# Tokens of a chunk in the order step by batch, and the fill of TensorE spread differently, in a recurrence with routed experts behind it

## The chip, the cores and the metric

One NeuronCore of a Trainium2 chip. The metric is the device time of one execution in microseconds; the kernel before is given as the median of three runs, and one further execution was profiled.

## The reference

For x of shape (2, 512, 128), two sequences of 512 steps:

```
xp = x @ Wx                                  # (2, 512, 128)
h_t = tanh(xp_t + h_{t-1} @ Wh)              # 512 steps, one after the other; h_0 = cond
logits = h @ Wr + br;  e = argmax(logits)    # 8 experts, one for each token
y = gelu(h @ W1[e] + b1[e]) @ W2[e] + b2[e]  # 128 -> 384 -> 128
out = x + y
```

## The kernel before

The 512 steps are cut into `NCH` = 16 chunks of `C` = 32 steps. A chunk has `N` = 64 tokens, 32 steps for each of `B` = 2 sequences, and features lie on the 128 partitions. The program is written out flat: TensorE, ScalarE and VectorE each have a loop over chunks `c` and steps `s` that issues, for each step, first the recurrence and then a share of the experts' work for the chunk before (`ffn_slot(c - 1, ...)`). The order of work on an engine is the order in which its instructions are written, and semaphores tie the engines together. The only transfers inside the loop are the stores of finished chunks, issued by SyncE.

One step of the recurrence, `step(t, q, s)`, works on two columns, one for each sequence:

- TensorE adds the input projection `xp16` (L518) and `Wh` times the rounded state `head` (L523) into `early`; then it adds three products into `pre`, two with the state's high part `hi` and one with its low part `lo` (all L511). The last one releases `summed`.
- ScalarE takes tanh of `pre` into `state` (L275) and again, rounded to 16 bits, into `head` (L277), and then tanh of `early` into the next step's `hi` (L281).
- VectorE computes `lo` from `state` and `hi` (L367). This operation and the readout of its accumulator appear as two instructions. The next step's last product on TensorE waits for `lo`.

`columns(buf, q, s)` picks a step's two columns. In `pre` and `xp16` they lie 32 elements apart, in `hi` and `lo` (laid out batch by step) too; `early`, `state` and `head` hold two neighbours.

Behind each step TensorE runs `ffn_slot`: at `s` = 0 the router (L582, L583), at `s` = `S_MASK` and the next one the masks of the experts (four matmuls of 64 columns each, L591), then one for the bias, and from `s` = `S_MM` = 7 on the experts' matmuls, `ROOM` = 6 of 64 columns in each step, with four left for step 31. At the steps `S_XP` (`S_XP0` in chunk 0) it projects a quarter of the next chunk's x (L506, `project_x`), which ScalarE copies to `xp16` at `S_XC` (`S_XC0` in chunk 0, L291).

`keep_busy(bank, left)` streams `left` columns through TensorE in matmuls of up to 256 whose result nobody reads (L534). `fill_behind(c, s)` says how many columns, by hand.

After the last step the last chunk's experts run alone: masks (L591), a second copy of the masks for ScalarE (L599, then L296), products of mask and state (L407, L420 on VectorE), the experts' matmuls, gelu (L314), `gm_hi` (L436), and the store.

Of the kernel before, what the change touches and what calls it, by code (L numbers as in the profile page):

```python
# [7 lines left out]
F16 = mybir.dt.float16  # L8
ACT = mybir.ActivationFunctionType

B, T, D = 2, 512, 128
E, H = 8, 384
KB = H // 128
C = 32
N = B * C
NCH = T // C
# [10 lines left out]
LAST = NCH - 1  # L27
S_MASK = 2
# [3 lines left out]
HALF = E // 2  # L32
# [20 lines left out]

QUARTERS = 4
S_XP, S_XC = (9, 15, 21, 27), 29
S_XP0, S_XC0 = (19, 22, 25, 28), 30
S_IDENT = 2
PIECE = 256
PIECES = E * H // PIECE
# [3 lines left out]
def fill_behind(c, s):  # L63

    if c == 0:
        return 320 if s in S_XP0 else 576 if s < C // 2 else 640
    if s < S_MM:
        return (512, 640, 384, 384, 576, 640, 640)[s]
    return 0 if s in S_XP else 256


FILL_ROUTING, FILL_MASKING = 2048, 512
# [9 lines left out]
def build(nc, head_x, head_h, xT, W1, W2, small, bias, out):  # L82
    ctx = ExitStack()
    with ctx:
        def sb(name, shape, dt=F32):
            return ctx.enter_context(nc.sbuf_tensor(name, shape, dt))

        def ps(name, shape, dt=F32):
            return ctx.enter_context(nc.psum_tensor(name, shape, dt))

        def sem(name):
            return ctx.enter_context(nc.semaphore(name))
# [22 lines left out]
        ident16 = sb("ident16", [128, 128], BF16)  # L115
# [4 lines left out]
        h0_up = sb("h0_up", [D, B])  # L120
        xp16 = sb("xp16", [D, 2, N], F16)
        head = sb("head", [D, B], F16)
        hi = sb("hi", [D, 2, B, C], F16)
        lo = sb("lo", [D, 2, B, C], F16)
        extreme = sb("extreme", [128, 1 + KB])
        logit = sb("logit", [N, E])
        top = sb("top", [N, 1])
# [2 lines left out]
        onehot = sb("onehot", [128, 4, 32], BF16)  # L130
# [15 lines left out]
        pre = ps("pre", [128, 2, 512])  # L146
# [47 lines left out]
        mask_copy_made = sem("mask_copy_made")  # L194
        mask_up_ready = sem("mask_up_ready")
# [14 lines left out]
        block = ctx.enter_context(nc.Block())  # L210

        def columns(buf, q, s):
            if buf is pre:
                return pre[:, q, s:s + C + 1:C]
            if buf is xp16:
                return xp16[:, q, s:s + C + 1:C]
            return buf[:, q, :, s]

        def before(q, s):
            return (q, s - 1) if s else (1 - q, C - 1)  # L220
# [8 lines left out]
        def mask_of(c, half):  # L229
            second = z[:, 0, 0:HALF * N] if c < LAST else early_flat  # L230
            return (mask[:, 0:HALF * N], second)[half].rearrange("p (e n) -> p e n", n=N)

        def last_mask_copy(half):
            return (pre[:, 1 - LAST % 2, 0:HALF * N], state_flat)[half].rearrange("p (e n) -> p e n", n=N)
# [130 lines left out]
        def _(dve):  # L365
# [14 lines left out]
                low_part(columns(lo, q, s), state[:, 0, :], columns(hi, q, s), 0).then_inc(lo_ready, 1)  # L380

            def ffn_slot(c, q, s):
                chunk_hi = hi[:, q:q + 1, :, :].rearrange("p o b s -> p o (b s)")
                chunk_lo = lo[:, q:q + 1, :, :].rearrange("p o b s -> p o (b s)")
                if c == 0 and s == 0:
                    dve.wait_ge(br_ready, 1)
                if s == 0:
# [38 lines left out]
                for k in range(KB):  # L426

                    if s == S_GELU[k] + (c == LAST):
                        dve.wait_ge(g_ready, KB * c + k + 1)
                        low_part(g_lo[:, k, :], g[:, k, :], g_hi[:, k, :], 1 + k).then_inc(g_lo_ready, 1)  # L430
                    elif s == S_GELU[k] + (c < LAST):
                        if c == LAST:
                            if k == 0:
                                dve.wait_ge(mask_up_ready, 2 * c + 2)
                            dve.wait_ge(g_hi_ready, KB * c + k + 1)
                        nc.vector.tensor_tensor(gm_hi[:, k, :, :], mask_up[:, :, :],  # L436
                                                g_hi[:, k:k + 1, :].to_broadcast([128, E, N]), ALU.mult)\
                          .then_inc(gm_ready, 1)
                    elif s == S_GELU[k] + 2:
                        dve.wait_ge(g_lo_ready, KB * c + k + 1)  # L440
                        nc.vector.tensor_tensor(gm_lo[:, k, :, :], mask_one[:, :, :],
                                                g_lo[:, k:k + 1, :].to_broadcast([128, E, N]), ALU.mult)\
                          .then_inc(gm_ready, 1)
# [43 lines left out]
            for c in range(1, NCH):  # L487
                q = c % 2
# [12 lines left out]
        def _(pe):  # L501
# [71 lines left out]
            def ffn_slot(c, q, s):  # L573
                if c == 0 and s == 0:
                    pe.wait_ge(wr_cast, 2)
                    pe.wait_ge(wr_split, 1)
                    pe.wait_ge(idents_cast, 2)
                if s == 0:
                    chunk_hi = hi[:, q, :, :].rearrange("p b s -> p (b s)")
                    chunk_lo = lo[:, q, :, :].rearrange("p b s -> p (b s)")  # L580
                    for i in range(2):
                        nc.tensor.matmul(z[0:N, 1, 64:64 + E], chunk_hi, Wr_pair[:, i, :], start=(i == 0), stop=False)  # L582
                    nc.tensor.matmul(z[0:N, 1, 64:64 + E], chunk_lo, Wr_low[:, :], start=False, stop=True)\  # L583
                      .then_inc(logits_made, 1)
                for half in range(2):
                    if s == S_MASK + half:
                        if half == 0:
                            pe.wait_ge(onehot_ready, c + 1)
                        for e in range(HALF):
                            own = onehot[:, 0, half * HALF + e:half * HALF + e + 1]  # L590
                            last = nc.tensor.matmul(mask_of(c, half)[:, e, :], own.to_broadcast([128, 128]),  # L591
                                                    ident16[:, 0:N], start=True, stop=True)
                        last.then_inc(mask_made, 1)
                if c == LAST and s == S_MASK + 2:

                    for half in range(2):
                        for e in range(HALF):
                            own = onehot[:, 0, half * HALF + e:half * HALF + e + 1]
                            last = nc.tensor.matmul(last_mask_copy(half)[:, e, :], own.to_broadcast([128, 128]),  # L599
                                                    ident16[:, 0:N], start=True, stop=True)  # L600
                        last.then_inc(mask_copy_made, 1)
                if s == S_MASK + 2:
                    nc.tensor.matmul(z[:, 1, 128:128 + N], onehot[:, :, :].rearrange("p i e -> p (i e)"),  # L603
                                     ident16[:, 0:N], start=True, stop=True).then_inc(onehotT_made, 1)
                for layer, k, e, part in passes_behind(s):
                    if c == 0 and (layer, k, e, part) == PASSES[0]:
                        pe.wait_ge(w1_split, PIECES)
                        pe.wait_ge(w2_split, PIECES)
                        pe.wait_ge(b_split, 2)
                    ffn_pass(c, layer, k, e, part)  # L610
# [19 lines left out]
            for c in range(1, NCH):  # L630
                q = c % 2
# [61 lines left out]
```

## Time and profile before

| | us |
|---|---|
| median of 3 runs | 343.55 |
| lowest and highest | 342.95, 345.67 |
| the profiled execution | 344.12 |
| its span, first to last instruction | 342.0 |
| TensorE busy (matmuls) | 333.4 |
| ScalarE busy | 214.3 |
| VectorE busy | 170.3 |

The mean granted clock of TensorE over the span is 0.955 of full speed. The busy time of TensorE includes the fill.

### The profile page before, as it was taken

What the parts mean: (1) busy time and instruction counts of PE and PEld (TensorE: products, weight loads), DVE (VectorE), ACT (ScalarE), POOL (GpSimd) and SP (SyncE); (2) the same over time, 40 slices, a digit from 0 to 9 for tenths busy, and PEclk for the clock granted to TensorE, in tenths of its full rate; (3) what the DMA queues carried; (4) which work ended last, traced back from release to release, by engine and by line L of the source; (5) the groups of instructions that cost most, each with busy time, mean ns of one, the idle gap of its engine ahead of it and who ended that gap; (6) DMA issues with size and microseconds to landing.
All of it is one profiled execution on the core that took longest, in us unless ns stands there. A gap on an engine that the chain in (4) does not pass through costs nothing.

```text
span 342.0 us, 15223 instructions
## 1 busy us (share of the span) xinstructions
PE 333.4 (97%) x5931; PEld 268.8 (79%) x5931; DVE 170.3 (50%) x1439; ACT 214.3 (63%) x1713; POOL 1.1 (0%) x15
## 2 busy tenths in 40 slices
PE   5999999999999999999999999999999999999997
PEld 4788878788787887888778888887888787887886
DVE  2774544454454535545354454535545454454545
ACT  5985666566666666666566566656656566566652
POOL 1000000000000000000000000000000000000000
PEclk9967999999999999989999898999989999899989
DMA  7600000000000000000000000000000000000000
GB/s 246 234 2 2 4 6 3 4 7 3 6 5 7 2 2 8 4 6 4 2 6 5 7 2 7 3 4 7 2 7 3 4 7 3 6 3 9 2 2 10
DMA packets 4390, 5.55 MB, mean 16 GB/s; under 512 B 2656, under 2 KB 2912, under 8 KB 4320
## 3 DMA queue, kind: packets, MB, share of 16 engines
q1 hardware_dynamic: 4176, 4.53, 4.1%
q8 instruction: 46, 0.75, 0.9%
q14 instruction: 24, 0.20, 0.2%
q10 hardware_dynamic: 144, 0.07, 0.1%
HBM read 4.07 MB, written 0.52 MB: 13 GB/s over the span
## 4 chain that ended last, share of the span: by engine, by line
PE 97%; issue 1%; DMA 1%; ACT 0%; DVE 0%
PE mask L534 20%; PE early L523 20%; PE pre L511 18%; PE z L560 11%; PE y L570 11%; PE early L518 6%; PE pre L506 4%; PE pre L534 4%; PE mask L591 1%; PE z L591 1%; PE z L582 1%; DMA head_x_sb<-in_head_x_dram 1%; PE z L542 1%; PE z L603 0%; PE pre L613 0%
## 5 line engine op out<-in xcount | busy, mean ns | idle before, releaser
L281 ACT ACTIVATE hi<-early 128x2 f16<-128x2 f32 x511 | 91.2, 179 | 117.9 <-PE early L523 114.9
L367 DVE CUSTOM_DVE_ANT_0 lo<-state,hi 128x2 f16<-128x2 f32 x512 | 85.5, 167 | 156.6 <-ACT state L275 130.1
L534 PE MATMUL mask<-Wh_pair,Wh_low 128*128 128x256 f16 (+2 forms) x577 | 131.9, 281 | 0.0
L511 PE MATMUL pre<-hi,Wh_pair 128*128 128x2 f16 x1022 | 97.9, 165 | 0.0
L518 PE MATMUL early<-xp,ident_up 128*128 128x2 f16 x511 | 91.5, 179 | 0.5 <-ACT xp L291 0.5
L523 PE MATMUL early<-head,Wh_pair 128*128 128x2 f16 x510 | 88.8, 174 | 1.9
L511 PE MATMUL pre<-lo,Wh_low 128*128 128x2 f16 x511 | 90.0, 176 | 0.0
L277 ACT ACTIVATE head<-pre 128x2 f16<-128x2 f32 x511 | 87.2, 171 | 0.0
L275 ACT ACTIVATE state<-pre 128x2 f32<-128x2 f32 x512 | 81.0, 158 | 0.7 <-PE pre L615 0.7
L523 PEld LDWEIGHTS early<-head,Wh_pair 128*128 128x128 f16 x510 | 51.2, 100 | 30.8
L518 PEld LDWEIGHTS early<-xp,ident_up 128*128 128x128 bf16 x511 | 51.4, 101 | 26.2 <-issue 2.7
L511 PEld LDWEIGHTS pre<-hi,Wh_pair 128*128 128x128 f16 x1022 | 63.9, 97 | 0.0
L534 PEld LDWEIGHTS mask<-Wh_pair,Wh_low 128*128 128x128 f16 x577 | 51.5, 101 | 2.8
L570 PE MATMUL y<-gm_hi,W_pair 128*128 128x64 f16 x768 | 52.2, 193 | 0.0
L511 PEld LDWEIGHTS pre<-lo,Wh_low 128*128 128x128 f16 x511 | 49.2, 96 | 0.0
L367 DVE DVE_READ_ACCUMULATOR2_ANT extreme<- 128x1 f32 x560 | 46.4, 83 | 0.0
L560 PE MATMUL z<-hm_hi,W_pair 128*128 128x64 f16 x768 | 44.7, 192 | 0.0
L570 PEld LDWEIGHTS y<-gm_hi,W_pair 128*128 128x128 f16 x768 | 35.0, 98 | 0.0
L560 PEld LDWEIGHTS z<-hm_hi,W_pair 128*128 128x128 f16 x768 | 31.6, 97 | 0.3 <-DVE hm_hi L407 0.2
L560 PE MATMUL z<-hm_lo,W_pair 128*128 128x64 f16 x384 | 28.8, 193 | 0.2 <-DVE hm_lo L420 0.2
L570 PE MATMUL y<-gm_lo,W_pair 128*128 128x64 f16 x384 | 26.3, 192 | 0.0
L436 DVE TENSOR_TENSOR gm_hi<-mask_up,g_hi 128x512 f16<-128x512 f16 x48 | 20.1, 419 | 0.9 <-ACT g_hi L314 0.9
(84 smaller groups left out, 289.3 us busy)
## 6 DMA issues: line engine op xcount, KB each, us to landing
W_sb<-in_W_dram SPq DMA_DIRECT2D x3, 512.0 KB, 6.3
W_sb<-in_W_dram SPq DMA_DIRECT2D x6, 256.0 KB, 7.4
out_dram<-y_sb SPq DMA_DIRECT2D x16, 32.0 KB, 1.5
x_sb<-in_xT_dram SPq DMA_DIRECT2D x1, 480.0 KB, 7.8
b_sb<-in_bias_dram SPq DMA_DIRECT2D x1, 256.0 KB, 7.9
head_x_sb<-in_head_x_dram SPq DMA_DIRECT2D x1, 96.0 KB, 2.4
head_h_sb<-in_head_h_dram ACTq DMA_DIRECT2D x1, 65.0 KB, 2.5
small_sb<-in_small_dram SPq DMA_DIRECT2D x1, 8.0 KB, 7.7
```

The lines of the kernel that those rows point to most:

```text
L275: nc.scalar.activation(state[:, 0, :], columns(pre, q, s), ACT.Tanh, scale=1 / PRE).then_inc(s_ready, 1)
L277: nc.scalar.activation(rounded, columns(pre, q, s), ACT.Tanh, scale=1 / PRE).then_inc(h_ready, 1)
L281: nc.scalar.activation(columns(hi, q, s), early[:, 0, :], ACT.Tanh, scale=1 / PRE).then_inc(e_ready, 1)
L367: return nc.vector.tensor_tensor_reduce(out=out, in0=v, in1=v_hi, scale=UP, scalar=0.0, op0=ALU.subtract, op1=ALU.max, accum_out=extreme[: ...
L436: nc.vector.tensor_tensor(gm_hi[:, k, :, :], mask_up[:, :, :], g_hi[:, k:k + 1, :].to_broadcast([128, E, N]), ALU.mult)\
L506: nc.tensor.matmul(pre[rows, q, own], Wx_up[:, rows], x_of(c)[:, own], start=(i % 2 == 0), stop=True, skip_group_check=True).then_inc(xp_m ...
L511: return nc.tensor.matmul(columns(pre, q, s), weights, state_part, start=False, stop=True, skip_group_check=True)
L518: nc.tensor.matmul(early[:, 0, :], ident_up[:, :], columns(xp16, q, s), start=True, stop=False)
L523: nc.tensor.matmul(early[:, 0, :], Wh_pair[:, 0, :], rounded, start=False, stop=True)\
L534: nc.tensor.matmul(bank[:, 2 * N:2 * N + n], Wh_low[:, :], stream[:, 0:n], start=True, stop=True)
L560: nc.tensor.matmul(z[:, k % 2, 0:N], W1_pair[:, part % 2, own], (hm_hi, hm_lo)[part // 2][:, e, :], start=(e == 0 and part == 0), stop=False)
L570: nc.tensor.matmul(y[:, 0:N], W2_pair[:, part % 2, own], (gm_hi, gm_lo)[part // 2][:, k, e, :], start=(k == 0 and e == 0 and part == 0), s ...
```

## The change

The order of the 64 tokens in a chunk becomes step by batch: the host lays out x accordingly and takes the output back, `hi` and `lo` become [D, 2, C, B], and `columns` gives two neighbours in all four buffers. `fill_behind` gives other numbers: 640 instead of 512 behind step 0, 704 instead of 640 behind steps 1, 5 and 6, 448 instead of 384 behind step 3, 640 instead of 576 behind step 4, 384 instead of 256 behind step 31, and 256 in the last chunk's steps of `S_XP`, which had none. In chunk 0 it gives 704 instead of 640 in the second half and 448 instead of 320 behind the projections, which move to other steps, with the copy of the projection one step later. In the last chunk the second copy of the masks is made half by half, behind each half of the masks, and VectorE no longer waits for `mask_up_ready` ahead of its first `gm_hi`.

```diff
--- before.py
+++ after.py
@@ -53,7 +53,7 @@
 
 QUARTERS = 4
 S_XP, S_XC = (9, 15, 21, 27), 29
-S_XP0, S_XC0 = (19, 22, 25, 28), 30
+S_XP0, S_XC0 = (19, 23, 27, 30), 31
 S_IDENT = 2
 PIECE = 256
 PIECES = E * H // PIECE
@@ -63,10 +63,12 @@
 def fill_behind(c, s):
 
     if c == 0:
-        return 320 if s in S_XP0 else 576 if s < C // 2 else 640
+        return 448 if s in S_XP0 else 576 if s < C // 2 else 704
     if s < S_MM:
-        return (512, 640, 384, 384, 576, 640, 640)[s]
-    return 0 if s in S_XP else 256
+        return (640, 704, 384, 448, 640, 704, 704)[s]
+    if s == C - 1:
+        return 384
+    return 0 if s in S_XP and c < LAST else 256
 
 
 FILL_ROUTING, FILL_MASKING = 2048, 512
@@ -120,8 +122,8 @@
         h0_up = sb("h0_up", [D, B])
         xp16 = sb("xp16", [D, 2, N], F16)
         head = sb("head", [D, B], F16)
-        hi = sb("hi", [D, 2, B, C], F16)
-        lo = sb("lo", [D, 2, B, C], F16)
+        hi = sb("hi", [D, 2, C, B], F16)
+        lo = sb("lo", [D, 2, C, B], F16)
         extreme = sb("extreme", [128, 1 + KB])
         logit = sb("logit", [N, E])
         top = sb("top", [N, 1])
@@ -210,11 +212,9 @@
         block = ctx.enter_context(nc.Block())
 
         def columns(buf, q, s):
-            if buf is pre:
-                return pre[:, q, s:s + C + 1:C]
-            if buf is xp16:
-                return xp16[:, q, s:s + C + 1:C]
-            return buf[:, q, :, s]
+            if buf is pre or buf is xp16:
+                return buf[:, q, s * B:(s + 1) * B]
+            return buf[:, q, s, :]
 
         def before(q, s):
             return (q, s - 1) if s else (1 - q, C - 1)
@@ -380,8 +380,8 @@
                 low_part(columns(lo, q, s), state[:, 0, :], columns(hi, q, s), 0).then_inc(lo_ready, 1)
 
             def ffn_slot(c, q, s):
-                chunk_hi = hi[:, q:q + 1, :, :].rearrange("p o b s -> p o (b s)")
-                chunk_lo = lo[:, q:q + 1, :, :].rearrange("p o b s -> p o (b s)")
+                chunk_hi = hi[:, q:q + 1, :, :].rearrange("p o s b -> p o (s b)")
+                chunk_lo = lo[:, q:q + 1, :, :].rearrange("p o s b -> p o (s b)")
                 if c == 0 and s == 0:
                     dve.wait_ge(br_ready, 1)
                 if s == 0:
@@ -430,8 +430,7 @@
                         low_part(g_lo[:, k, :], g[:, k, :], g_hi[:, k, :], 1 + k).then_inc(g_lo_ready, 1)
                     elif s == S_GELU[k] + (c < LAST):
                         if c == LAST:
-                            if k == 0:
-                                dve.wait_ge(mask_up_ready, 2 * c + 2)
+
                             dve.wait_ge(g_hi_ready, KB * c + k + 1)
                         nc.vector.tensor_tensor(gm_hi[:, k, :, :], mask_up[:, :, :],
                                                 g_hi[:, k:k + 1, :].to_broadcast([128, E, N]), ALU.mult)\
@@ -576,8 +575,8 @@
                     pe.wait_ge(wr_split, 1)
                     pe.wait_ge(idents_cast, 2)
                 if s == 0:
-                    chunk_hi = hi[:, q, :, :].rearrange("p b s -> p (b s)")
-                    chunk_lo = lo[:, q, :, :].rearrange("p b s -> p (b s)")
+                    chunk_hi = hi[:, q, :, :].rearrange("p s b -> p (s b)")
+                    chunk_lo = lo[:, q, :, :].rearrange("p s b -> p (s b)")
                     for i in range(2):
                         nc.tensor.matmul(z[0:N, 1, 64:64 + E], chunk_hi, Wr_pair[:, i, :], start=(i == 0), stop=False)
                     nc.tensor.matmul(z[0:N, 1, 64:64 + E], chunk_lo, Wr_low[:, :], start=False, stop=True)\
@@ -591,14 +590,13 @@
                             last = nc.tensor.matmul(mask_of(c, half)[:, e, :], own.to_broadcast([128, 128]),
                                                     ident16[:, 0:N], start=True, stop=True)
                         last.then_inc(mask_made, 1)
-                if c == LAST and s == S_MASK + 2:
-
-                    for half in range(2):
-                        for e in range(HALF):
-                            own = onehot[:, 0, half * HALF + e:half * HALF + e + 1]
-                            last = nc.tensor.matmul(last_mask_copy(half)[:, e, :], own.to_broadcast([128, 128]),
-                                                    ident16[:, 0:N], start=True, stop=True)
-                        last.then_inc(mask_copy_made, 1)
+                        if c == LAST:
+
+                            for e in range(HALF):
+                                own = onehot[:, 0, half * HALF + e:half * HALF + e + 1]
+                                last = nc.tensor.matmul(last_mask_copy(half)[:, e, :], own.to_broadcast([128, 128]),
+                                                        ident16[:, 0:N], start=True, stop=True)
+                            last.then_inc(mask_copy_made, 1)
                 if s == S_MASK + 2:
                     nc.tensor.matmul(z[:, 1, 128:128 + N], onehot[:, :, :].rearrange("p i e -> p (i e)"),
                                      ident16[:, 0:N], start=True, stop=True).then_inc(onehotT_made, 1)
@@ -661,7 +659,7 @@
     def laid(name, *shape):
         return _np.asarray(inputs[name]).reshape(shape) if shape else _np.asarray(inputs[name])
 
-    x_feature = laid("x", B, NCH, C, D).transpose(3, 1, 0, 2).reshape(D, NCH, N)
+    x_feature = laid("x", B, NCH, C, D).transpose(3, 1, 2, 0).reshape(D, NCH, N)
     bias = _np.zeros((128, H + D), _np.float32)
     small = _np.zeros((D, 2 * E), _np.float32)
     for i in range(2):
@@ -689,4 +687,4 @@
     build(nc, *args, out)
     r = _run(nc, [arrays], core_ids=[0])
     got = r.results[0]["out_0_dram"]
-    return _np.ascontiguousarray(got.reshape(D, NCH, B, C).transpose(2, 1, 3, 0).reshape(B, T, D))
+    return _np.ascontiguousarray(got.reshape(D, NCH, C, B).transpose(3, 1, 2, 0).reshape(B, T, D))
```

## Rows read from the trace of the kernel before

**Rows 1.** Page parts 2 and 4: granted clock in slices, chain that ended last.

```profile
PEclk9967999999999999989999898999989999899989
...
PE 97%; issue 1%; DMA 1%; ACT 0%; DVE 0%
```

**Rows 2.** Before and in chunk 7: length; busy PE, PEld, DVE, ACT, POOL; clock.

```profile
29.97:149.43 119.46, 118.66 (x2163) 95.22 (x2162) 58.22 (x514) 74.77 (x616) 0.00 (x0) 1.00 0.02 4
149.43:152.85 3.42, 3.42 (x52) 2.82 (x50) 2.08 (x17) 2.21 (x17) 0.00 (x0) 0.50 0.06 14
```

**Rows 3.** Stretches between starts of L275: length, ACT busy (count), granted clock.

```profile
127.98:148.35 20.37, 5.05 (x32) 1.00 0.02 5
148.35:168.91 20.56, 5.09 (x32) 0.92 0.02 5
19.32:25.66 6.34, 1.44 (x9) 0.53 0.01 3
25.66:30.54 4.88, 1.14 (x7) 0.56 0.00 0
323.68:327.00 3.32, 0.80 (x5) 0.51 0.00 0
```

**Rows 4.** Timeline, one step at full clock: start us, us, engine, line.

```profile
131.57 0.18 PE L511 MATMUL pre<-lo,Wh_low 128*128 128x2 f16 x1
...
131.61 0.43 PE L534 MATMUL mask<-Wh_pair,Wh_low 128*128 128x256 f16 x3
...
131.89 0.18 PE L518 MATMUL early<-xp,ident_up 128*128 128x2 f16 x1
131.97 0.17 DVE L367 CUSTOM_DVE_ANT_0 lo<-state,hi 128x2 f16<-128x2 f32 x1
...
132.08 0.18 PE L523 MATMUL early<-head,Wh_pair 128*128 128x2 f16 x1
```

**Rows 5.** Timeline of step 0 of chunk 2, full clock.

```profile
46.56 0.39 PE L534 MATMUL mask<-Wh_pair,Wh_low 128*128 128x256 f16 x2
46.67 0.17 DVE L367 CUSTOM_DVE_ANT_0 lo<-state,hi 128x2 f16<-128x2 f32 x1 [0.47 <-ACT state L275]
...
46.79 0.17 PE L518 MATMUL early<-xp,ident_up 128*128 128x2 f16 x1
...
46.90 0.18 PE L511 MATMUL pre<-lo,Wh_low 128*128 128x2 f16 x1
```

**Rows 6.** Timeline of chunk 0, the copy of a projection on ScalarE.

```profile
4.59 0.23 ACT L291 ACTIVATE xp<-pre 128x64 f16<-128x64 f32 x1
```

**Rows 7.** Lines L523 and L511, whole span: ns minimum/median/maximum.

```profile
L523 PE MATMUL early<-head,Wh_pair x510: 163/177/187, 5.6 to 331.7; 128*128 128x2 f16 x170
...
L511 PE MATMUL pre<-lo,Wh_low x511: 165/178/189, 5.1 to 331.9; 128*128 128x2 f16 x171
```

**Rows 8.** Lines L367 (108 to 148 us) and L389 of VectorE, the same columns.

```profile
L367 DVE DVE_READ_ACCUMULATOR2_ANT extreme<- x69: 80/83/85, 108.5 to 148.0; 128x1 f32 x69
L367 DVE CUSTOM_DVE_ANT_0 lo<-state,hi x63: 166/166/169, 108.4 to 147.9; 128x2 f16<-128x2 f32 x63
...
L389 DVE CUSTOM_DVE_ANT_0 logit<-z,br_up x16: 151/153/158, 26.0 to 332.8; 64x8 f32<-64x8 f32 x16
L389 DVE DVE_READ_ACCUMULATOR2_ANT top<- x16: 73/76/77, 26.1 to 332.9; 64x1 f32 x16
```

**Rows 9.** Timeline of the tail: the last chunk's masks and what waits for them.

```profile
333.97 0.28 PE L599 MATMUL pre<-ident,onehot 128*128 128x64 bf16 x4
...
334.57 0.38 ACT L296 ACTIVATE mask_one<-state 128x256 f16<-128x256 f32 x1
...
334.98 0.42 DVE L420 TENSOR_TENSOR hm_lo<-mask_one,lo 128x512 f16<-128x512 f16 x1 [0.17 <-ACT mask_one L296]
...
335.94 0.22 ACT L314 ACTIVATE g_hi<-z 128x64 f16<-128x64 f32 x1 [0.26 <-PE z L542]
...
336.26 0.43 DVE L436 TENSOR_TENSOR gm_hi<-mask_up,g_hi 128x512 f16<-128x512 f16 x1 [0.86 <-ACT g_hi L314]
```

## The prediction

> **What bounds the kernel now.** I read the slices and the chain first. The chain lies on TensorE for 97% of the span [rows 1], which settles little: the fillers of `keep_busy` occupy that engine whenever it has nothing else. The slices tell more. The granted clock is not full everywhere: two slices early on (the end of chunk 0 and the start of chunk 1) and six single slices later are marked down [rows 1]. One of these stretches, opened up, lies from 149.43 to 152.85 us at a clock of 0.50, behind 119 us at 1.00, with TensorE busy in both [rows 2]. It begins 1.08 us after chunk 7 starts (at 148.35 [rows 3]), thus right behind steps 31 and 0. By the code these two stream 512 columns of FFN, router and fill each, beside some 640 in every other step, so they are the lightest pair.
>
> The price is in the lengths of whole stretches. A chunk of 32 steps at full clock takes 20.37 us (0.637 a step), and one with a half-clock stretch takes 20.56 [rows 3]. A step at full clock is a loop through three engines: the matmul of `lo` at 131.57, then `state`, then VectorE's `lo` at 131.97, then the next `lo` matmul [rows 4]. The 640 columns fit beside it: L518 stands behind three fillers and starts at 131.89, while the next operation that the loop needs, L523, starts at 132.08 because it waits for `head` [rows 4]. So at full clock a step is bound by latency and TensorE has some 0.19 us to spare; at half clock the columns take twice as long and TensorE sets the step.
>
> The exception is step 0. There the router's three matmuls stand ahead of the fill, and behind the fill come L518 at 46.79 and the `lo` matmul at 46.90, with no gap left in the queue; VectorE began this `lo` at 46.67 [rows 5]. The 0.23 us from there to the matmul is what the same handover takes in an ordinary step (131.97 to 131.57 + 0.64 = 132.21, so 0.24 [rows 3, 4]). Queue and loop therefore arrive together: step 0 has no room for more columns.
>
> **The change, term by term.** The sum is made against the profiled execution, 344.12 us (span 342.0 and 2.1 around it), which stands 0.6 above the median of 343.55 and within the three runs.
>
> *Fill and clock.* The change puts 128 columns more into steps 31 and 0, 64 more into five of the six steps 1 to 6 (none into step 2), 64 into the second half of chunk 0, 128 beside chunk 0's projections, whose steps also stand further apart, and 256 into the four empty steps of the last chunk. I take it that this holds the clock, since it fills the places behind which the clock fell. The reasons: of the 15 chunks after the first only seven show a fall, all others ran at full clock with the old columns, and each place gets at least as much as its neighbours. What that returns:
> five chunks like chunk 7 (six marked slices less the one in chunk 15 [rows 1]), each 20.56 - 20.37 = 0.19 [rows 3]: 0.95.
> Chunk 15: five steps in 3.32 us instead of 5 x 0.637 = 3.18 [rows 3]: 0.14.
> Chunk 0: nine steps in 6.34 us instead of 5.73 [rows 3]: 0.61.
> Chunk 1: seven steps in 4.88 us instead of 4.46 [rows 3]: 0.42.
> Together -2.12 us. The bounds are 0, if nothing holds, and this.
>
> *What the columns cost at full clock.* In step 0, 512 columns take from 46.56 to 46.79, 0.23 us [rows 5], so 128 take 0.057. There is no cover, as shown, so it moves `lo` and the loop by all of it: 15 chunks x 0.057 = +0.86 us. In steps 1 to 6, 64 columns take 0.03, and the cover is the wait of L518's successor for `head`, 0.19 us [rows 4]: nothing. If that cover were gone it would be 5 x 0.03 x 15 = 2.2 us. Step 31 comes up to the 640 that fit [rows 4]: nothing. The 128 columns beside four projections of chunk 0 cost between nothing and 4 x 0.057 = 0.23; I take 0.1, nearer the ordinary step, which has cover. The copy of chunk 1's projection (L291, 0.23 us [rows 6]) moves from step 30 to 31 of chunk 0. On ScalarE it is queued ahead of the estimate that follows, and TensorE's next L518, first of its step, waits for it; its cost lies between nothing and its length, and as it begins right behind `head` while the matmuls behind L518 have to wait for `head` and `lo` anyhow, I take 0.1.
>
> *Order of the tokens.* Four accesses of the loop turn from two elements far apart into two neighbours: the matmul's moving `lo` and its output in `pre`, ScalarE's read of `pre`, VectorE's read of `hi` and write of `lo`. The nearest rows: L523 has neighbours at both ends and takes 177 ns, the `lo` matmul of L511 has both far apart and takes 178 [rows 7]. So 1 ns a step on TensorE. On VectorE the same operation over eight neighbours takes 153 ns where `lo` with two takes 166 [rows 8]. That would be 13 ns or more, but on `lo` follows the readout of the accumulator, and it is the readout that ends the pair: 83 ns, beside 76 for the other one's, so 7 at most [rows 8]. I take 0 for VectorE, as a readout holds a single column whose place does not change. ScalarE I take at 0: no row shows `pre` read both ways by one function. A loss is excluded below about 1 ns, since no row with neighbours is slower than its counterpart. So 1 ns x 511 = -0.5 us, bounds +0.5 and -(1 + 7) x 511 = -4.1.
> A rule against so small a value: the Trainium skill (PSUM — Partial Sum Buffer, Specifications (TRN2)) gives PSUM lines of 8 bytes and says that any access that is not contiguous slows matmuls significantly. By it this term would be the largest of all. The 178 beside 177 ns [rows 7] do not bear it out for two columns.
>
> *Tail.* The last chunk's copies of the mask are made half by half. The four matmuls of a half take 0.28 us with 0.19 for one alone, 0.03 each [rows 9], so the first copy is ready four of them, 0.12 us, sooner. ScalarE's second `mask_one`, at 334.57, comes sooner with it, and VectorE had been idle for 0.17 ahead of L420 for want of it [rows 9]: the 0.12 fits into that and goes through to the end. The original masks of the second half come 0.12 later; what hides that is VectorE's L407 on the first half, and if it did not, the gain would be gone. The removed wait of VectorE: L436 starts 0.10 after `g_hi` ends (335.94 + 0.22 to 336.26 [rows 9]); between 0 and 0.10, I take 0.06. Together -0.18 us.
>
> Sum: 344.12 - 2.12 + 0.86 + 0.1 + 0.1 - 0.5 - 0.18 = 342.4 us, 0.3% under the median.
>
> **Rivals.** *A: stride is dear, and it sits on the loop.* If VectorE's pair ends 7 ns sooner, 342.4 - 7 x 511 ns = 338.8 us. For it: 153 beside 166 for fewer elements. Against: the readout behind it and TensorE's single ns. The page on PSUM named above would point the same way.
>
> *B: the clock falls all the same, and the wider fill makes it dearer (slower).* Then nothing of the 2.12 returns, and at half clock, where TensorE sets the step, 64 more columns cost 2 x 0.03 = 0.06: five such steps in each of five chunks, 1.5 us, and in chunk 0 some seven, 0.4. 342.4 + 2.12 + 1.5 + 0.4 = 346.4 us. For it: the clock fell in some chunks and not in others with the same code, so the columns are not all that decides. Against: the fall that I opened follows the lightest steps. It decides from about two falls on: a fall costs 0.19 + 0.3, and 343.55 is 1.15 above the forecast; eight or more bring 347.
> The Trainium skill (TensorE: Matmul & The Clock Gate, Why this matters for your kernels) blames drops in mid-kernel on idle gaps between bursts of matmuls. By that alone the fill would be no remedy here and B would hold; but in the stretch ahead of this fall TensorE was busy for 118.66 of 119.46 us [rows 2], so the clock fell without such a gap.
>
> **How the numbers follow.** The forecast 342.4 has 0.62, A 0.20, B 0.18. The forecast's own range is 341.9 to 343.5. The range of 8 in 10 reaches through A, with the bound of 4.1, to 338.5, and on the other side to three falls of B, 344.6. It leaves out B's upper part, 0.13, and 0.05 below. A measurement of this kernel, whose three runs spread over 0.8%, can tell about 1% from no change. Faster by over 1% means under 340.1: nearly all of A, 0.19. Slower by over 1% means over 347: the part of B with eight falls, 0.07. The rest, 0.74, is within 1%.
>
> **What would show it.** Right: all slices from the third on at full clock but for the ends; chunks of 20.4 us with none at 20.56 or above; step 0 of each chunk 0.06 longer, with L523 and `lo` pushed back behind three fillers; L511 and L367 as long as before; L420 0.12 us sooner after the masks. Wrong: any slice marked down in the middle (B), or a step under 0.63 us in the middle of a chunk with L367's pair shorter (A). If step 0 does not lengthen, the queue had room that the rows hide, and 0.86 us more is gained.

## The result, and the profile after

The changed kernel takes 339.44 us (median of five runs, 339.32 to 339.82) against 343.57 (342.95 to 345.67) for the kernel before: a ratio of 0.9869, with a 95% interval from 0.985 to 0.9888. That is 1.3% faster. The profiled execution took 339.65 us, with a span of 337.5. That is 4.47 us less than the 344.12 of the profiled execution before.

The page of the kernel after, slices of the granted clock and chain that ended last (the answer to [rows 1]):

```profile
PEclk9999999999999999999999999999999999999999
...
PE 97%; issue 1%; DMA 1%; ACT 1%; DVE 0%
```

The chain still lies on TensorE for 97%, as a filler occupies that engine whenever nothing else does. What differs is the clock: no slice is marked down. Next come stretches between starts of `state` on ScalarE (length, ScalarE busy with the number of operations, clock), which answer to [rows 3]: chunk 5, its step 0 and four ordinary steps of it.

```profile
105.70:125.91 20.21, 5.04 (x32) 1.00 0.02 4
105.70:106.37 0.67, 0.16 (x1) 1.00 0.00 0
116.46:118.97 2.51, 0.63 (x4) 1.00 0.00 0
```

The same view of the kernel before, for the same chunk and steps, which the rows ahead of the prediction do not have:

```profile
107.61:127.98 20.37, 5.05 (x32) 1.00 0.02 4
107.61:108.25 0.63, 0.16 (x1) 1.00 0.00 0
118.42:120.96 2.54, 0.63 (x4) 1.00 0.00 0
```

Read the third row of each: four ordinary steps at full clock take 2.51 instead of 2.54 us, so a step is some 7 ns shorter. The second row shows the opposite, step 0 longer by 0.04. Over the chunk 0.16 is left (20.37 to 20.21), also where the clock had never fallen.

Step 0 of chunk 2 in the timeline (start, duration, engine, line), which answers to [rows 5]:

```profile
45.19 0.45 PE L533 MATMUL mask<-Wh_pair,Wh_low 128*128 128x256 f16 x3
...
45.29 0.16 DVE L367 CUSTOM_DVE_ANT_0 lo<-state,hi 128x2 f16<-128x2 f32 x1 [0.46 <-ACT state L275]
45.38 0.08 DVE L367 DVE_READ_ACCUMULATOR2_ANT extreme<- 128x1 f32 x1
...
45.47 0.17 PE L517 MATMUL early<-xp,ident_up 128*128 128x2 f16 x1
...
45.57 0.16 PE L510 MATMUL pre<-lo,Wh_low 128*128 128x2 f16 x1
```

L517 now starts 0.18 us behind `lo`'s operation on VectorE (45.47 less 45.29), where it was 0.12 (46.79 less 46.67 [rows 5]), and the matmul of `lo` stands behind it: 0.28 after that operation began instead of 0.23. The third filler pushes the queue past the loop.

The loop's operations by line (count, then minimum, median and maximum in ns). First those on TensorE over the span, which answer to [rows 7], then VectorE's pair from 108 to 148 us, which answers to [rows 8]:

```profile
L522 PE MATMUL early<-head,Wh_pair x510: 163/177/178, 5.6 to 326.9; 128*128 128x2 f16 x170
...
L510 PE MATMUL pre<-lo,Wh_low x511: 163/177/187, 5.0 to 327.1; 128*128 128x2 f16 x171
...
L367 DVE DVE_READ_ACCUMULATOR2_ANT extreme<- x69: 81/83/85, 108.5 to 147.7; 128x1 f32 x69
L367 DVE CUSTOM_DVE_ANT_0 lo<-state,hi x63: 159/159/162, 108.5 to 147.6; 128x2 f16<-128x2 f32 x63
```

TensorE's matmul of `lo` went from 178 to 177 ns. VectorE's `lo` went from 166 to 159, while the readout behind it kept its 83. Nor does the readout end sooner: it starts 0.09 us after `lo`'s operation in the kernel after (45.38 less 45.29, above) and in the kernel before (46.76 here, less 46.67 [rows 5]).

```profile
46.76 0.08 DVE L367 DVE_READ_ACCUMULATOR2_ANT extreme<- 128x1 f32 x1
```

In nanoseconds, as medians over ordinary steps at full clock, the readout starts 85 and ends 168 behind the start of `lo`'s operation in both kernels. The semaphore that releases TensorE's matmul of `lo` nevertheless comes 179 behind it instead of 184, and the step takes 629 instead of 637. So of the step's 7 to 8 ns, 4 to 5 lie between the start of `lo`'s operation and its semaphore.

The tail, the last `state` first (the answer to [rows 9]):

```profile
327.27 0.16 ACT L275 ACTIVATE state<-pre 128x2 f32<-128x2 f32 x1
...
329.63 0.38 ACT L296 ACTIVATE mask_one<-state 128x256 f16<-128x256 f32 x1
...
330.04 0.43 DVE L420 TENSOR_TENSOR hm_lo<-mask_one,lo 128x512 f16<-128x512 f16 x1
...
331.00 0.22 ACT L314 ACTIVATE g_hi<-z 128x64 f16<-128x64 f32 x1 [0.26 <-PE z L541]
...
331.25 0.42 DVE L435 TENSOR_TENSOR gm_hi<-mask_up,g_hi 128x512 f16<-128x512 f16 x1 [0.79 <-ACT g_hi L314]
```

and the last `state` of the kernel before:

```profile
332.09 0.16 ACT L275 ACTIVATE state<-pre 128x2 f32<-128x2 f32 x1
```

From the last `state` to L420 it is 2.77 us; before it was 334.98 [rows 9] less 332.09, so 2.89. L435 starts 0.03 after `g_hi` ends (331.00 + 0.22 to 331.25), where its counterpart L436 waited 0.10 [rows 9]. The output tile is ready 0.18 us sooner after the last state. The final store, however, landed 0.5 us later in this one execution (SyncE's wait for it was 1.5 us, before 1.0).

Where the 4.47 us went, worked out from these rows and the starts of `state` in the other chunks: the clock 2.12, as the prediction had it from [rows 3]; the shorter step some 0.21 in each of 16 chunks (20.37 to the 20.16 of the order alone, below), 3.4; the tail 0.18. Against that stand step 0 and what it leaves to step 1, 15 x 0.05 = 0.7 (20.16 to 20.21), the copy at step 31, 0.1, and the later store, 0.5. The sum is 4.4.

### The profile page after: what moved, and what is told of

Same layout as the page of the kernel before. It is cut to its first block, busy times and chain, and to the rows that moved or that the text cites. A ratio compares the mean times of both kernels' runs of the same rounds, so it can differ in the third digit from the quotient of the medians.

```text
span 337.5 us, 15290 instructions
## 1 busy us (share of the span) xinstructions
PE 328.3 (97%) x5965; PEld 263.0 (78%) x5965; DVE 170.1 (50%) x1439; ACT 212.2 (63%) x1713; POOL 1.1 (0%) x15
## 4 chain that ended last, share of the span: by engine, by line
PE 97%; issue 1%; DMA 1%; ACT 1%; DVE 0%
PE early L522 21%; PE mask L533 20%; PE pre L510 17%; PE z L559 11%; PE y L569 11%; PE early L517 5%; PE pre L505 4%; PE pre L533 3%; PE mask L590 1%; PE z L581 1%; DMA head_x_sb<-in_head_x_dram 1%; PE z L590 1%; PE z L541 1%; PE z L601 0%; PE pre L611 0%
## 5 line engine op out<-in xcount | busy, mean ns | idle before, releaser
L281 ACT ACTIVATE hi<-early 128x2 f16<-128x2 f32 x511 | 88.0, 172 | 115.2 <-PE early L522 113.2
L367 DVE CUSTOM_DVE_ANT_0 lo<-state,hi 128x2 f16<-128x2 f32 x512 | 81.6, 159 | 152.1 <-ACT state L275 125.4
L533 PE MATMUL mask<-Wh_pair,Wh_low 128*128 128x256 f16 (+3 forms) x611 | 130.7, 269 | 0.0
L510 PE MATMUL pre<-hi,Wh_pair 128*128 128x2 f16 x1022 | 96.2, 163 | 0.0
L517 PE MATMUL early<-xp,ident_up 128*128 128x2 f16 x511 | 88.9, 174 | 0.7 <-ACT xp L291 0.5
L275 ACT ACTIVATE state<-pre 128x2 f32<-128x2 f32 x512 | 80.7, 158 | 1.0 <-PE pre L613 1.0
L522 PEld LDWEIGHTS early<-head,Wh_pair 128*128 128x128 f16 x510 | 49.2, 97 | 33.7
L517 PEld LDWEIGHTS early<-xp,ident_up 128*128 128x128 bf16 x511 | 49.3, 96 | 25.2 <-issue 0.6
L533 PEld LDWEIGHTS mask<-Wh_pair,Wh_low 128*128 128x128 f16 x611 | 52.4, 98 | 2.0
L367 DVE DVE_READ_ACCUMULATOR2_ANT extreme<- 128x1 f32 x560 | 46.4, 83 | 0.0
L435 DVE TENSOR_TENSOR gm_hi<-mask_up,g_hi 128x512 f16<-128x512 f16 x48 | 20.2, 420 | 0.8 <-ACT g_hi L314 0.8
```

The source lines that it names most:

```text
L275: nc.scalar.activation(state[:, 0, :], columns(pre, q, s), ACT.Tanh, scale=1 / PRE).then_inc(s_ready, 1)
L281: nc.scalar.activation(columns(hi, q, s), early[:, 0, :], ACT.Tanh, scale=1 / PRE).then_inc(e_ready, 1)
L367: return nc.vector.tensor_tensor_reduce(out=out, in0=v, in1=v_hi, scale=UP, scalar=0.0, op0=ALU.subtract, op1=ALU.max, accum_out=extreme[: ...
L510: return nc.tensor.matmul(columns(pre, q, s), weights, state_part, start=False, stop=True, skip_group_check=True)
L517: nc.tensor.matmul(early[:, 0, :], ident_up[:, :], columns(xp16, q, s), start=True, stop=False)
L522: nc.tensor.matmul(early[:, 0, :], Wh_pair[:, 0, :], rounded, start=False, stop=True)\
```

## The experiments

The theory after the result: the clock, held by the fill, gives back 2.1 us, and the order gives some 0.2 us a chunk through VectorE's write of `lo`, while step 0 pays for its columns. The rivals: the shorter step itself keeps the clock up, or the gain sits in PSUM or in the read of `hi`. Each ratio below is against the kernel before on the same chip.

**The order without the fill.** The kernel before, with only the new order: the edits of `hi`, `lo`, `columns`, the four `rearrange` and the host's two `transpose`.

> The kernel before with the new order of the tokens alone; the old fill, the old tail. Theory (three parts that add up): the order shortens the loop by 6 ns in each of 511 steps (VectorE's lo to its semaphore 183 to 179, the lo matmul 192 to 190 ns), 3.1 us, and leaves the clock as it was: 340.5 us, with half-clock stretches still to be seen behind step 0 of some chunks and in chunk 0. Rival (the shorter step alone holds the clock, as the same columns lie closer together): no half-clock stretch, 3.1 + 2.1 less, 338.4 us. Rival (all comes from the fill): 343.5 us.

Measured: 343.17 us (12 runs, 341.03 to 344.56), ratio 0.9963 (0.9939 to 0.9987). The page's clock, then stretches of `state` as above: chunk 5; step 0 of chunk 7; two further steps of chunk 7; chunk 7.

```profile
PEclk9976999979999999979899797899999899797879
...
106.64:126.80 20.16, 5.04 (x32) 1.00 0.02 4
...
146.95:147.79 0.84, 0.16 (x1) 0.50 0.00 0
...
147.79:149.13 1.33, 0.31 (x2) 0.50 0.00 0
...
146.95:167.47 20.52, 5.05 (x32) 0.92 0.02 5
```

The order by itself shortens the chunk as expected, to 20.16 us, yet little reaches the end: 0.4%, with an interval from 0.1 to 0.6%. The time lies near the 343.5 of the last rival, that all comes from the fill, but for another reason than it gave, as the chunk did become shorter; the other two miss. More chunks fall (by the starts of `state`, eight of the 14 from chunk 1 to 14, where it was six), and a fall costs more: chunk 7 takes 20.52, 0.36 over its neighbour, where it was 0.19 [rows 3]. Two reasons show. At half clock the columns set the step, so two steps take 1.33 us in both kernels (before, in chunk 7: the row below), and the 6 ns are worth nothing there. And the fall now includes step 0, 0.84 us. That the shorter step holds the clock is refuted. The other runs agree that more time goes at half clock: the mean granted clock is 0.941 over the twelve runs and 0.953 over the 23 of the kernel before on that chip. Why the order makes the clock fall in more chunks, and sooner, stays open.

Two steps of chunk 7 at half clock in the kernel before:

```profile
150.30:151.63 1.33, 0.33 (x2) 0.50 0.12 25
```

**The fill without the order.** The kernel before with the new `fill_behind`, `S_XP0` and `S_XC0`.

> The kernel before with the new fill and the moved projections of chunk 0 alone; the old order of the tokens, the old tail. Theory: the clock holds throughout (2.1 us back), step 0 pays 0.05 in 15 chunks (0.8) and the later copy of the projection 0.1; the other steps stay at 634 to 636 ns: 342.4 us, 0.3% under the kernel before. Rival (all comes from the fill): 339.5 us with steps of 628 ns. Rival (the clock falls in spite of the fill): 344.5 to 346 us and marked slices.

Measured: 342.81 us (12 runs, 342.44 to 343.47), ratio 0.9961 (0.9945 to 0.9977). The clock, chunk 5, its step 0 and four ordinary steps:

```profile
PEclk9999999999999999999999999999999999999999
...
106.75:127.18 20.44, 5.06 (x32) 1.00 0.02 4
106.75:107.42 0.67, 0.16 (x1) 1.00 0.00 0
117.63:120.17 2.54, 0.63 (x4) 1.00 0.00 0
```

The fill alone holds the clock in every slice, with the old step of 0.635 us; in the other runs the mean clock is 0.995 or more. The prediction's terms for it (-2.12 + 0.86 + 0.1 + 0.1) give 343.06 for a profiled execution; this one took 343.01. That it comes so close is in part luck: step 0 paid 15 x 0.04 = 0.6 and not 0.86, while the final store landed later (SyncE's wait for it was 1.2 us, before 1.0). The order is worth 0.23 us in a chunk once the clock is held (20.44 to 20.21), by the ratios 0.9961 - 0.9869 = 0.92%, 3.2 us, in which the change in the tail is contained. Alone, order and fill give 0.37% and 0.39%; together, with the tail, 1.31%.

**Step 0 with its old fill, and with more.** In the kernel after, the first number of the list is 512, and then 768.

```diff
-        return (640, 704, 384, 448, 640, 704, 704)[s]
+        return (512, 704, 384, 448, 640, 704, 704)[s]
```

> The changed kernel with 512 instead of 640 columns behind step 0. Theory: step 0 goes back from 671 to 628 ns, 15 times 0.04 is 0.6 us, if the clock holds without these columns: 338.8 us. If they are what holds the clock, half-clock stretches return behind step 0 of some chunks, with 704 columns a step: at least 0.3 us for each, so 339.5 us with two and 341 with seven.

> The changed kernel with 768 instead of 640 columns behind step 0. Theory (TensorE's queue is what ends last in step 0): 128 columns more take 0.055 each time, step 0 goes from 671 to 726 ns, 15 chunks make 0.8 us: 340.3 us. Rival (step 0 is long for another reason, the router's matmuls or VectorE): 339.4 us and 671 ns.

Measured: 338.25 us (ratio 0.9827, 0.9802 to 0.9851) with 512, and 340.35 (0.989, 0.9861 to 0.9919) with 768, on one chip. Chunk 5 and its step 0, with 512 columns:

```profile
105.53:125.69 20.15, 5.04 (x32) 1.00 0.02 4
105.53:106.16 0.63, 0.16 (x1) 1.00 0.00 0
```

and step 0 with 768:

```profile
105.86:106.58 0.72, 0.16 (x1) 1.00 0.00 0
```

Step 0 takes 628, 671 and 724 ns with 512, 640 and 768 columns (from its starts). The second 128 columns cost 53 ns, near the 57 taken from [rows 5]; the first cost 43, so some slack was left. These columns bring nothing here: without them the clock stays full and the time is lower. Not all of the 1.2 us under the kernel after is theirs: step 0 and what it leaves to step 1 make up 0.7, and the last store landed sooner (SyncE's wait for it was 1.0 us, in the kernel after and with 768 columns 1.5).

**The two elements of `lo` far apart again.** In the kernel after, everything else in the new order:

```diff
-        lo = sb("lo", [D, 2, C, B], F16)
+        lo = sb("lo", [D, 2, N, APART], F16)
...
+            if buf is lo:
+                return lo[:, q, s * B:(s + 1) * B, 0]
```

with `APART` = 32, so that neighbours lie 64 bytes apart, as they did before.

> The changed kernel with the two elements of lo 64 bytes apart again (a buffer with gaps; hi, pre and xp16 stay neighbours). Theory 1 (VectorE's 4 ns come from the write of lo): lo on VectorE back from 159 to 166 ns, step back from 628 to 632 ns, 2 us more, 341.4 us. Theory 2 (they come from its read of hi): 159 ns and 628 ns, 339.4 us. If TensorE's 2 ns come from the moving operand, the lo matmul and one ns or two of the step go with it.

Measured: 351.89 us, ratio 1.0257 (1.0209 to 1.0306). VectorE's pair from 108 to 148 us, VectorE's `hm_lo` in the same view, and four ordinary steps:

```profile
L370 DVE CUSTOM_DVE_ANT_0 lo<-state,hi x62: 158/167/168, 108.1 to 147.8; 128x2 f16<-128x2 f32 x62
...
L423 DVE TENSOR_TENSOR hm_lo<-mask_one,lo x2: 1020/1020/1021, 114.0 to 134.8; 128x512 f16<-128x512 f16 x2
...
121.07:123.60 2.53, 0.63 (x4) 1.00 0.00 0
```

Only the ordinary step may be compared: `lo` is back at 167 ns, and four steps take 2.53 us, between the 2.51 of the kernel after and the 2.54 of the kernel before. In medians of a step that is 634 ns between 629 and 637, so some 5 of the 8 ns come back. The semaphore behind `lo` is back wholly, at 184 ns behind the operation's start. The edit also spreads `lo` for TensorE, which reads it; its matmul went from 177 to 178 ns. The whole time is no measure, since `hm_lo` now reads the gapped buffer and takes 1020 instead of 420 ns (the row below), which stretches the steps it lies beside, and the clock fell again in some chunks (mean 0.966).

`hm_lo` and the router's weight load in the kernel after, the second for the experiment that follows:

```profile
L420 DVE TENSOR_TENSOR hm_lo<-mask_one,lo x2: 418/420/421, 109.8 to 130.0; 128x512 f16<-128x512 f16 x2
...
L581 PEld LDWEIGHTS z<-Wr_pair,hi x32: 106/108/109, 24.8 to 327.7; 128*64 128x64 f16 x32
```

**The two elements of `hi` far apart again.** The same edit on `hi`.

> The changed kernel with the two elements of hi 64 bytes apart again (lo, pre and xp16 stay neighbours). Theory 1 (VectorE's gain is in the write of lo): lo on VectorE stays at 159 ns and the step at 628, while ScalarE's estimate (L281) goes back from 172 to 178 ns off the loop: 339.4 us. Theory 2 (it is in the read of hi): 166 ns, 632 ns, 341.4 us.

Measured: 345.42 us, ratio 1.0036 (1.0017 to 1.0056), the clock full in the profiled execution and at 0.994 or more in the others. The same pair, `hm_hi`, the router's weight load, and four ordinary steps:

```profile
L370 DVE CUSTOM_DVE_ANT_0 lo<-state,hi x63: 153/159/160, 108.2 to 147.8; 128x2 f16<-128x2 f32 x63
...
L417 DVE TENSOR_TENSOR hm_hi<-mask_up,hi x4: 584/585/587, 110.1 to 131.4; 128x256 f16<-128x256 f16 x4
...
L584 PEld LDWEIGHTS z<-Wr_pair,hi x32: 184/194/203, 24.8 to 333.2; 128*64 128x64 f16 x32
...
118.25:120.76 2.51, 0.63 (x4) 1.00 0.00 0
```

The ordinary step keeps its 2.51 us and `lo` its 159 ns although it reads `hi` from far apart. The semaphore, too, stays at 179 ns behind the start. So of VectorE's two accesses it is the write of `lo` that the order made cheaper. In the total other readers of the buffer show, `hm_hi` with 585 instead of 288 ns and the weight load with 194 instead of 108.

**PSUM and the projection far apart again.** In the kernel after, `columns` takes `buf[:, q, s:s + C + 1:C]` for `pre` and `xp16`, and the projections read x with the matching stride.

> The changed kernel with the columns of pre and xp16 32 elements apart again (hi and lo stay neighbours; the projection reads x with a stride instead). Theory (TensorE's 2 ns lie in its output to pre, ScalarE reads it alike): step 630 instead of 628 ns, 1 us more, 340.4 us, ScalarE's state at 157 ns as ever. Rival (they lie in the moving operand): 628 ns, 339.4 us. Rival by a dear stride in PSUM: more than 5 ns a step, over 342 us.

Measured: 339.85 us, ratio 0.9879 (0.9845 to 0.9913). The matmul of `lo`, a chunk and four ordinary steps:

```profile
L510 PE MATMUL pre<-lo,Wh_low x511: 164/178/188, 5.0 to 327.7; 128*128 128x2 f16 x171
...
105.91:126.16 20.25, 5.04 (x32) 1.00 0.02 4
116.68:119.20 2.52, 0.63 (x4) 1.00 0.00 0
```

The matmul is back at its 178 ns and a chunk costs 0.04 us more, 1.3 ns a step. So a small part of the gain sits in these accesses, and the rival that most of it sits in PSUM is refuted. The Trainium skill (PSUM — Partial Sum Buffer, Specifications (TRN2)) says that an access that is not contiguous slows matmuls significantly; for two columns that lie apart the trace does not agree: 178 beside 177 ns.

**Which columns hold the clock.** First all of steps 0 to 6 get their old columns back and step 31 keeps its 384 (the wider fill of chunk 0 and of the last chunk stays too); then step 31 and step 0 alone go back to 256 and 512, and the rest stays.

```diff
-        return (640, 704, 384, 448, 640, 704, 704)[s]
+        return (512, 640, 384, 384, 576, 640, 640)[s]
```

```diff
-        return (640, 704, 384, 448, 640, 704, 704)[s]
+        return (512, 704, 384, 448, 640, 704, 704)[s]
...
-        return 384
+        return 256
```

> The changed kernel with the old columns behind steps 0 to 6 (512, 640, 384, 384, 576, 640, 640), so that of the fill within a chunk only step 31's 128 more columns are left, beside chunk 0's and the last chunk's. Theory (the fall came from two light steps next to each other, one of them mended is enough): clock full throughout, 338.3 us, as with 512 columns behind step 0 alone. Rival (the columns behind steps 1 to 6 are needed as well): half-clock stretches at the starts of some chunks, 0.3 us for each, 339 to 342 us.

> The changed kernel with both light steps as before (512 columns behind step 0, 256 behind step 31), the wider fill behind steps 1 to 6 and all else kept. Theory (the clock falls behind the two light steps side by side, whatever stands behind the other steps): half-clock stretches at the starts of several chunks, each costing 0.3 us or more, up to 0.6 where it reaches step 0: 340 to 342.5 us, several marked slices. Rival (the columns behind steps 1 to 6 also hold the clock): 338.3 us, no marked slice.

Measured: with step 31's columns alone 338.24 us, ratio 0.9834 (0.9805 to 0.9863), at full clock in all five runs, chunk 5 and its step 0 at 20.15 and 0.63 us as with 512 columns behind step 0; with the light pair back 341.51 (six runs, 340.27 to 343.33), ratio 0.9934 (0.9902 to 0.9965), with a mean clock of 0.95 to 0.985 in every run. With the light pair back, the clock, chunk 7, two of its steps, the half-clock stretch and what stands ahead of it, and the work of each engine up to that chunk (length; TensorE, its weight loads, VectorE, ScalarE, GpSimd; clock):

```profile
PEclk9999999999999999969999999998969999999999
...
146.09:167.25 21.16, 5.05 (x32) 0.84 0.02 5
...
148.38:149.82 1.44, 0.33 (x2) 0.50 0.11 23
...
145.00:145.90 0.90, 0.89 (x16) 0.63 (x15) 0.34 (x4) 0.43 (x4) 0.00 (x0) 1.00 0.00 0
145.92:152.72 6.80, 6.80 (x99) 5.83 (x96) 3.40 (x30) 3.68 (x32) 0.00 (x0) 0.50 0.03 7
...
30.00:146.09 116.09, 115.36 (x2127) 92.43 (x2125) 56.65 (x500) 72.43 (x605) 0.00 (x0) 1.00 0.02 4
```

The version with only step 0 at 512 columns, which differs from this one in step 31 alone (384 instead of 256) and kept full clock in all its five runs, in that same stretch:

```profile
30.00:146.09 116.09, 115.35 (x2134) 92.64 (x2130) 56.75 (x501) 72.57 (x606) 0.00 (x0) 1.00 0.02 4
```

The falls come back at the light pair, in three chunks, and go when step 31 alone has 128 more columns. They begin sooner than in the kernel before: there 1.08 us into the chunk, here in the last step of the chunk ahead or just behind it (145.91, where chunk 7 starts at 146.09), so behind step 31's columns and ahead of most of step 0's. With the pair at its old columns the wider fill elsewhere went with fewer falls (three chunks, where the order alone had eight), but it does not prevent them and makes them dearer: a step with 704 columns in all at half clock takes 0.72 us (1.44 for two) instead of 0.667, and chunk 7 takes 21.16, about 0.97 over a neighbour. The last two rows show that TensorE was busy for the same time, 115.36 and 115.35 of 116.09 us, in both kernels up to the chunk in which the clock falls in one and not in the other. The Trainium skill (TensorE: Matmul & The Clock Gate, Why this matters for your kernels) blames drops in mid-kernel on idle gaps between bursts; here the same busy time stood ahead of either outcome, and streamed columns at one place in the chunk made the difference. That step 31's columns suffice was seen in the new order alone; in the old one only the whole fill was run.

**The copy of the projection at step 30.** The kernel with step 31's columns alone, and in it `S_XP0, S_XC0 = (19, 23, 26, 29), 30`.

> The changed kernel with the old columns behind steps 0 to 6 and, in chunk 0, the projections at steps 19, 23, 26 and 29 and their copy at step 30. Theory (the copy at step 31 holds up the next chunk's first L517): the last step of chunk 0 goes from 721 to 630 ns, 0.09 us, 338.15 us beside the 338.24 measured with the copy at step 31; a difference of the order of the runs' spread, so the step in the trace decides. Rival (it is the projection at step 30, not the copy): some other step of chunk 0 stays long and the sum is the same.

Measured: 338.7 us, ratio 0.9833 (0.9814 to 0.9853), but an ordinary step took a nanosecond more than in the run it was to be compared with; so it said little about 0.1 us. Both were run again together, on one chip:

> The kernel of e8 (old columns behind steps 0 to 6, copy at step 31) on the same chip as the one of e10, since the two before ran on different chips whose ordinary steps differ by 1 ns. It stands for the comparison alone: a last step of chunk 0 of 721 ns.

> The kernel of e10 on the same chip as e11. Theory: a last step of chunk 0 of 646 ns and so 0.07 us less than e11, with all other steps alike. Rival (the earlier projections cost it elsewhere): no difference in the sum.

Measured: 338.84 us (338.83 to 338.91, ratio 0.9842, 0.9818 to 0.9866) without the move and 338.75 (338.64 to 338.84, ratio 0.9838, 0.9814 to 0.9862) with it. The last step of chunk 0 without it:

```profile
24.18:24.90 0.72, 0.16 (x1) 1.00 0.00 0
```

and with the copy at step 30:

```profile
24.25:24.89 0.65, 0.16 (x1) 1.00 0.00 0
```

The step is 0.07 us shorter, and the medians differ by 0.09. The copy at step 31 costs about the 0.1 predicted. Three versions are the fastest and can't be told apart: step 31's columns alone (ratios 0.9834 and 0.9842), the same with the copy at step 30 (0.9833 and 0.9838), and the one that only gives step 0 its 512 columns (0.9827). They lie 0.3 to 0.4% under the kernel after (0.9869); of this the sooner store, 0.5 us, is over 0.1%.

## Why the prediction was right or wrong

It said 342.4 us and, with 0.74, within 1%. The time came out at 339.44, inside the range, but faster by over 1%, which had 0.19. Point by point:

- *The clock is held by the fill*: right. The fill alone does it, the order alone does not, and the 2.12 us came back. Its reason, that the fill goes to the places at which the clock fell, is borne out for the light pair; within that pair step 31's columns suffice, and those behind steps 0 to 6 turned out not to be needed for it.
- *Step 0 pays in full*: right in its mechanism; only the size was a little off, 0.043 us (0.04 in the old order, 0.63 to 0.67) instead of 0.057, as queue and loop did not arrive quite together: some 0.01 us was left.
- *Steps 1 to 6 pay nothing, chunk 0's projections 0.1, the copy 0.1*: the wider fill is free but for 4 ns in step 1, the steps with chunk 0's projections and those behind them last some 5 ns longer than ordinary ones (the last one 17), about 0.05 us together instead of 0.1, the copy 0.09.
- *The tail gives 0.18*: right, with L420 0.12 sooner and the wait ahead of `gm_hi` down from 0.10 to 0.03; the later store lies beyond it.
- *The order of the tokens gives 0.5*: **this is the step that failed.** TensorE's 1 ns on its matmul was right. VectorE was taken at 0 "as a readout holds a single column whose place does not change". The readout did keep its 83 ns and its place, and still the semaphore behind it came 4 to 5 ns sooner, with `lo`'s operation, which lost 7 to 8. So the end of the readout's row did not price the wait. With `lo` apart the semaphore was back and most of the step with it, with `hi` apart neither. The term is some 3.4 us (16 x 0.21; 3.2 by the ratios) instead of 0.5. VectorE's 4 to 5 ns are 2.0 to 2.6 us of it; with `pre` and `xp16` apart 1.3 ns a step came back; how the small rest divides among the other accesses no run here tells, nor why the semaphore moves while the readout's row does not.
- *Rival A* (7 ns on VectorE, 338.8 us) is what came to pass for the most part: a strided access was dear on the loop. That its 7 ns and the bound of 4.1 us, which carried the range down to 338.5, came so near was luck: they stood for the difference between two readouts (83 less 76 [rows 8]), and the readout did not change. The row for the operation, 153 beside 166 ns [rows 8], pointed the right way, but its 13 ns would have been too much.
- *Rival B* did not happen, yet its price a step was right where its condition was made: 64 columns more cost 0.053 us at half clock (0.72 less 0.667), and 0.06 had been forecast. A whole fall was dearer than its 0.19 + 0.3, as it took in step 0 and up to nine steps: 0.5 to 0.97 us a chunk with the light pair back. Its marks of 344.6 for three falls and 347 for eight do not follow from that price either, which gives 343.9 and 346.3; the time came out on the other side, so nothing hangs on them.

What the sum had not got is that its two large terms hang together: the order is worth 3.2 us with the clock held and 1.3 (0.4 to 2.1 by its interval) without, since a step at half clock is set by the columns and the clock fell in more chunks.

## What to carry to other kernels

In a loop bound by latency, an operation's own length can count even if another instruction of the same engine stands behind it and keeps its own: do not take it at nothing, but let the row in which the same operation is shorter set the bound (here 13 ns, of which 7 to 8 came about and 4 to 5 reached the semaphore). A clock that falls in mid-kernel may hang on one light place in a period; try columns there first, where TensorE has room, and leave alone the step whose queue already arrives with the loop. Two changes of which one shortens the step and the other holds the clock should be measured together as well as apart, since the first pays in full only under the second.

## What the runs showed of the hardware

- A 16-bit write of two elements 64 bytes apart cost VectorE 7 to 8 ns more than one of two neighbours (166 or 167 beside 159), and put off the semaphore behind it by 4 to 5 (184 beside 179 after the operation's start), though the readout between kept start and end; reading `hi` so cost it nothing (159).
- Other readers suffer far more from elements 64 bytes apart: `hm_lo` took 1020 ns instead of 420, `hm_hi` 585 instead of 288, TensorE's load of a 128x64 weight 194 instead of 108.
- The order of the tokens alone made the clock fall in more chunks, eight instead of six, with no column less in any step. This was seen in one profiled execution, and the mean clock of all its runs, 0.941 beside 0.953, fits it; its cause is open.
- With TensorE busy for 115.36 of 116.09 us the clock fell, and with 115.35 of 116.09 it did not; 128 streamed columns in one step of 32 were the only difference between the programs.
